# The first tile of a field-interaction kernel: K's loads behind POOL's count of gathers, four turns a block later

## The chip, the cores and the metric

One core of a Trainium2 chip runs the program. The time is device microseconds of one execution; runs of the same kernel agree within about one per cent. The engines are TensorE (PE, with PEld for its weight loads), VectorE (DVE), ScalarE (ACT), GpSimd (POOL) and SyncE (SP, which only issues transfers here).

## What is computed

A batch of 1024 samples, 32 id fields each. Every id picks a row of 64 floats from its field's table; each of the 496 pairs of fields gives one number through a 64 x 64 matrix of its own; those and 16 dense features go through a three-layer network.

```python
e = jnp.stack([tbl_0[ids[:, 0]], ..., tbl_31[ids[:, 31]]], axis=1)
p = e[:, ROW_IDX]
q = e[:, COL_IDX]
z = jnp.einsum('bne,hne,bnh->bn', p, kernel, q)
h = jnp.concatenate([z, dense_ctx], axis=1)
h = jnp.maximum(h @ W_top1 + b_top1, 0.0)
h = jnp.maximum(h @ W_top2 + b_top2, 0.0)
y = h @ W_top3
```

## The kernel before

Everything is float32. The batch is cut into 8 tiles of 128 samples. For each tile POOL issues 32 indirect transfers (gathers), one per field, that write `emb` (samples on partitions). PE turns `emb` in parts, two fields at a time, into PSUM, and DVE copies a turned part to `emb_t` (embedding on partitions). K, the 496 matrices, lies in SBUF as `k_sb`, ordered by 32 blocks; SP loads it once, in 16 loads of two blocks and 512 KB each.

A tile's work is 32 blocks. In block n PE multiplies turned fields with K into `u_ps`, DVE multiplies the result with the other field's values, and ACT (with DVE for four slots) adds up a straight block (`prod_s`), or PE adds up a turned one (`prod_t`, by `pick_sums`). `u_ps` has three slots, used in rotation by turns and blocks alike in the order that `slot_uses` writes down; `SLOT_USE` numbers the uses. PE raises `slot_filled` when a use is filled and waits for `slot_emptied` of the use three before; DVE raises `slot_emptied` when it has read one. Parts are numbered as in `FIRST_PARTS`: part 0 is field pairs 0 to 3 (gathers 0 to 7), parts 1 to 6 two pairs each (four gathers). A block can start when the parts that it reads are copied (`turned`): in the first tile block 2 needs part 1, block 4 part 2, block 8 part 3, block 12 part 4, block 18 part 5, block 24 part 6.

POOL's gathers are held back. In the first tile the first 16 are issued at once, and some later ones wait for an emptied use (`FIRST_GATHERS`: gather 16 for part 1's copy, 18 for block 2, 20 for part 2, 23 for block 4, 24 for block 5, 27 for part 3, 29 for block 6, 31 for block 7). In later tiles a gather waits until PE has filled a certain block (`GATHER_AT`; the first of tile 1 wait for block 6 of the first tile, the eighth for block 10), and behind each stands a nop that counts up `issued`; from block 11 on PE waits for that count so that gathers due five blocks before are out.

SP issues, in this order, the ids of the first tile, the identity, the other ids, K's 16 loads, then `pick_sb`, the dense features and the network's weights. The lines of the loads before are 312 to 320; PE's turns are line 491, its blocks 510 (turned) and 517 (straight), DVE's copies 408 and its products 421 (turned) and 434 (straight), POOL's gathers 299 and their nops 304.

Of the kernel before, what the change touches and what calls it, by code (L numbers as in the profile page):

```python
# [27 lines left out]
BANK = SLOTS * EMBED  # L28
# [41 lines left out]
FIRST_PARTS = [(0, 4), (4, 6), (6, 8), (8, 10), (10, 12), (12, 14), (14, 16)]  # L70
# [29 lines left out]
def gather_at(t, f):  # L100

    early = f < len(GATHER_AT)
    return (t - 1) * NB + GATHER_AT[f] if early else t * NB + OWN_GATHER_AT[f - len(GATHER_AT)]
# [56 lines left out]

K_PER_LOAD = 2

K_WITH_PART = [4, 6, 8, 10, 12, 14, 16]

FIRST_TURN_AT = {0: 0, 2: 1, 4: 2, 6: 3, 10: 4, 16: 5, 21: 6}
EARLY_TURN_AT = 27
TURN_AT = {5: 1, 13: 2}

# [1 line left out]
def slot_uses():  # L172

    uses = []
    for t in range(TILES):
        for n in range(NB):
            if t == 0 and n in FIRST_TURN_AT:
                uses.append(("turn", 0, FIRST_TURN_AT[n]))
            uses.append(("u", t, n))
# [10 lines left out]
def used(t, n):  # L190

    return SLOT_USE["u", t, n] + 1
# [20 lines left out]
def build(nc, ids, tables, k_pairs, dense, w1, b1, w2, b2, w3, ident, pick, out):  # L213
    with ExitStack() as ctx:
        def sb(name, shape, dt=F32):
            return ctx.enter_context(nc.sbuf_tensor(name, shape, dt))

        def sem(name):
            return ctx.enter_context(nc.semaphore(name))

        k_sb = sb("k_sb", [P, NB * BANK])
# [28 lines left out]
        first_gathered = [sem(f"first_gathered{p}") for p in range(len(FIRST_PARTS))]  # L250
        gathered = [[sem(f"gathered{b}_{p}") for p in range(len(PARTS))] for b in range(EMBS)]
        k_loaded = [sem(f"k_loaded{c}") for c in range(NB // K_PER_LOAD)]
        issued = sem("issued")
        slot_filled = sem("slot_filled")
        slot_emptied = sem("slot_emptied")
        summed_v = sem("summed_v")
# [18 lines left out]
        last = TILES - 1  # L275
# [8 lines left out]
        @block.gpsimd  # L284
        def _(pool):
            pool.wait_ge(first_ids_loaded, 16)
            for t in range(TILES):
                if t == 1:
                    pool.wait_ge(ids_loaded, 16)
                for f in range(FIELDS):  # L290
                    parts = PARTS if t else FIRST_PARTS
                    part = next(p for p, (_, stop) in enumerate(parts) if f < 2 * stop)
                    arrived = gathered[t % EMBS][part] if t else first_gathered[part]

                    if t > 0:
                        pool.wait_ge(slot_filled, used(*divmod(gather_at(t, f), NB)))
                    elif f in FIRST_GATHERS:
                        pool.wait_ge(slot_emptied, SLOT_USE[FIRST_GATHERS[f]] + 1)
                    nc.gpsimd.indirect_dma_start(  # L299
                        emb[t % EMBS][:, f * EMBED:(f + 1) * EMBED], None, tables[f],  # L300
                        bass.IndirectOffsetOnAxis(ap=ids_sb[:, t, f:f + 1], axis=0),
                    ).then_inc(arrived, 16)
                    if t > 0:
                        pool.nop().then_inc(issued, 1)

        @block.sync
        def _(sp):
            by_tile = ids.rearrange("(t p) f -> p t f", p=P)
            sp.dma_start(ids_sb[:, 0], by_tile[:, 0]).then_inc(first_ids_loaded, 16)
            sp.dma_start(id_sb[:], ident).then_inc(id_loaded, 16)  # L310
            sp.dma_start(ids_sb[:, 1:], by_tile[:, 1:]).then_inc(ids_loaded, 16)
            c = 0
            for p, stop in enumerate(K_WITH_PART):
                while c < stop:
                    if c == 1 or (c > 1 and c == K_WITH_PART[p - 1]):
                        first, last = FIRST_PARTS[p]
                        sp.wait_ge(first_gathered[p], 16 * 2 * (last - first))
                    cols = slice(c * K_PER_LOAD * BANK, (c + 1) * K_PER_LOAD * BANK)
                    sp.dma_start(k_sb[:, cols], k_pairs[:, cols]).then_inc(k_loaded[c], 16)
                    c += 1  # L320
            sp.dma_start(pick_sb[:], pick).then_inc(pick_loaded, 16)
            for t in range(TILES):
                sp.dma_start(h0[t][:, STRAIGHT:], dense[bass.ts(t, P), :]).then_inc(dense_loaded, 16)
            sp.dma_start(w1_sb[:], w1.rearrange("(c p) n -> p c n", p=P)).then_inc(weights_loaded, 16)
            sp.dma_start(w2_sb[:], w2.rearrange("(c p) n -> p c n", p=P)).then_inc(weights_loaded, 16)
            sp.dma_start(w3_sb[:], w3).then_inc(weights_loaded, 16)
            sp.dma_start(b1_sb[:], b1).then_inc(weights_loaded, 16)
            sp.dma_start(b2_sb[:], b2).then_inc(weights_loaded, 16)
            for t in range(TILES):
                sp.wait_ge(y_copied, t + 1)  # L330
                sp.dma_start(out[:, bass.ts(t, P)], y_row[:, bass.ts(t, P)]).then_inc(stored, 16)
            sp.wait_ge(stored, 16 * TILES)
# [68 lines left out]
        def _(dve):  # L401
            def copy_turned(t, part):
                at = SLOT_USE["turn", t, part]
                dve.wait_ge(slot_filled, at + 1)
                first, last = FIRST_PARTS[part] if t == 0 else PARTS[part]

                turned_half = u_ps[at % USLOTS][:].rearrange("p (h m b) -> p m h b", h=HALVES, b=P // 2)
                nc.vector.tensor_copy(emb_t[t % 2][:, first:last, :].rearrange("p m (h b) -> p m h b", h=HALVES),  # L408
                                      turned_half[:, :last - first]).then_inc(slot_emptied, 1)

            def multiply(t, n):
                at = SLOT_USE["u", t, n]
                dve.wait_ge(slot_filled, at + 1)
                u = u_ps[at % USLOTS][:].rearrange("p (h x) -> p h x", h=HALVES)
                if TURNED[n]:
                    at = t * NT + T_INDEX[n]
                    if at >= TRING:
                        dve.wait_ge(picked, at - TRING + 1)
                    (_, i0, _, _), = BLOCKS[n]
                    low = emb_t[t % 2][:, i0 // 2:i0 // 2 + LOW, :].rearrange("p k b -> p (k b)")  # L420
                    done = nc.vector.tensor_tensor(  # L421
                        prod_t[at % TRING][:].rearrange("p (h x) -> p h x", h=HALVES), u,
                        low.unsqueeze(1).to_broadcast([P, HALVES, BANK]), ALU.mult)
                else:
                    at = t * NS + S_INDEX[n]
                    if at >= SRING:

                        dve.wait_ge(summed_a, at - SRING + 1)
                        dve.wait_ge(summed_v, at - SRING + 1)
                    product = prod_s[at % SRING][:].rearrange("p (h x) -> p h x", h=HALVES)  # L430
                    for _, i0, w, s in BLOCKS[n]:
                        cols = slice(s * EMBED, (s + w) * EMBED)
                        low = emb[t % EMBS][:, i0 * EMBED:(i0 + w) * EMBED]
                        done = nc.vector.tensor_tensor(  # L434
                            product[:, :, cols], u[:, :, cols],
                            low.unsqueeze(1).to_broadcast([P, HALVES, w * EMBED]), ALU.mult)
                done.then_inc(slot_emptied, 1)
# [10 lines left out]
            for t in range(TILES):  # L448
                for n in range(NB):
                    if t == 0 and n in FIRST_TURN_AT:  # L450
                        copy_turned(0, FIRST_TURN_AT[n])
                    multiply(t, n)
# [17 lines left out]
        def _(pe):  # L470
# [142 lines left out]
            for t in range(TILES):  # L613
# [3 lines left out]
                for n in range(NB):  # L617
                    if t == 0 and n in FIRST_TURN_AT:
                        turn_part(0, FIRST_TURN_AT[n])
                    block_u(t, n)  # L620
# [79 lines left out]
```

## Time and profile before

| | us |
| --- | --- |
| median of three runs | 534.22 (529.22 to 534.97) |
| the profiled execution | 531.64 |
| its span | 529.8 |
| PE busy in it | 444.2 (84%) |
| DVE busy | 363.9 (69%) |
| ACT busy | 330.0 (62%) |
| POOL busy | 241.9 (46%) |

The span runs from the first instruction to the last; the 1.8 us beside it lie around it. Times in the rows below are microseconds from the span's start. A "busy" time of PE counts matmuls whose ends are modelled. POOL's rows are rough. "issue" is idle time that the profile puts down to nothing; "another core or an unknown queue" or "remote" is a release that the profile can't name.

### The profile page before, as it was taken

Reading aid. Unit: us, or ns where it says so; the run is one execution under the profiler, and the core shown is the slowest. Engines: PE = TensorE matmul, PEld = TensorE weight load, DVE = VectorE, ACT = ScalarE, POOL = GpSimd, SP = SyncE. Lnnn points to the kernel's source line nnn. Section 1 sums busy time; section 2 is a strip of 40 time slices with the busy share of each in tenths; the row PEclk is TensorE's granted clock in tenths of the full one; section 3 lists DMA queues with packets and bytes.
Section 4 is the critical chain, followed back from the end, with each engine's and each line's share of the span. In section 5 each row is a group of like instructions: output and inputs, shape, how many; then the busy total and the mean of one; then the engine's idle time right before and its main releaser. Section 6 shows DMA issues by size and latency. Waiting matters only on the chain.

```text
span 529.8 us, 13543 instructions
## 1 busy us (share of the span) xinstructions
PE 444.2 (84%) x4528; PEld 313.2 (59%) x4528; DVE 363.9 (69%) x479; ACT 330.0 (62%) x2887; POOL 241.9 (46%) x260
## 2 busy tenths in 40 slices
PE   0366469988799898997999898998989988899998
PEld 0244336665565676756656675656757565566866
DVE  0245377966688656975778674986669757598992
ACT  0154266685676666686765955766665956568982
POOL 6557564445624654345634456236543456340000
PEclk9866598998999888998999978998899979899999
DMA  3655711001100101011100011001100110000000
GB/s 72 220 179 182 224 26 20 14 19 21 24 14 14 24 19 19 12 20 23 22 16 19 18 18 24 14 15 21 23 17 13 21 20 20 19 15 7 2 4 0
DMA packets 14566, 19.53 MB, mean 37 GB/s; under 512 B 7193, under 2 KB 7841, under 8 KB 14497
## 3 DMA queue, kind: packets, MB, share of 16 engines
q0 software_dynamic: 8192, 8.40, 8.3%
q1 hardware_dynamic: 6304, 10.27, 6.2%
q8 instruction: 36, 0.59, 0.5%
q14 instruction: 34, 0.27, 0.2%
HBM read 18.65 MB, written 0.00 MB: 35 GB/s over the span
## 4 chain that ended last, share of the span: by engine, by line
PE 58%; issue 22%; POOL 9%; DVE 6%; another core or an unknown queue 4%; DMA 1%; POOLq 0%; ACT 0%; DVEq 0%
PE u_ps L510 19%; PE u_ps L517 18%; PE side_ps L532 11%; POOL emb L299 9%; PE side_ps L566 4%; DVE prod_s L434 4%; PE u_ps L491 2%; PE side_ps L575 1%; DVE h L444 1%; PE u_ps L593 1%; DVE prod_t L421 1%; DVE emb_t L408 1%; PE side_ps L585 1%; DMA emb<-tbl,ids_sb 0%
## 5 line engine op out<-in xcount | busy, mean ns | idle before, releaser
L342 ACT ACTIVATE prod_s<-prod_s 128x64 f32<-128x64 f32 x1408 | 300.1, 319 | 161.2 <-issue 82.9
L299 POOL DMA_INDIRECT emb<-tbl,ids_sb x256 | 241.7, 944 | 236.2 <-PE u_ps L517 136.4
L342 ACT ACTIVATION_READ_ACCUMULATOR prod_s<-prod_s 128x1 f32 x1408 | 269.8, 231 | 23.8 <-issue 23.4
L421 DVE TENSOR_TENSOR prod_t<-u_ps,emb_t 128x1024 f32<-128x1024 f32 x128 | 155.2, 1218 | 96.8 <-remote 57.5
L510 PEld LDWEIGHTS u_ps<-emb_t,k_sb 64*128 64x128 f32 x2048 | 147.9, 204 | 76.0 <-issue 41.2
L510 PE MATMUL u_ps<-emb_t,k_sb 64*128 64x128 f32 x2048 | 162.8, 295 | 31.6 <-issue 15.6
L434 DVE TENSOR_TENSOR prod_s<-u_ps,emb 128x640 f32<-128x640 f32 (+4 forms) x192 | 158.1, 860 | 39.7 <-remote 23.3
L517 PE MATMUL u_ps<-k_sb,emb_t 64*128 64x512 f32 (+4 forms) x768 | 160.1, 508 | 20.5 <-issue 13.3
L517 PEld LDWEIGHTS u_ps<-k_sb,emb_t 64*128 64x128 f32 x768 | 69.2, 203 | 55.4 <-issue 41.0
L532 PE MATMUL side_ps<-prod_t,pick_sb 128*32 128x256 f32 x1024 | 80.9, 387 | 12.7 <-issue 12.0
L532 PEld LDWEIGHTS side_ps<-prod_t,pick_sb 128*32 128x32 f32 x1024 | 37.6, 110 | 42.9 <-issue 27.6
L444 DVE TENSOR_REDUCE h<-prod_s 128x4 f32<-128x256 f32 x128 | 52.2, 408 | 0.0
L408 DVE COPY emb_t<-u_ps 128x512 f32<-128x512 f32 (+2 forms) x28 | 21.3, 761 | 21.2 <-PE u_ps L491 15.8
L566 PEld LDWEIGHTS side_ps<-h_t,w_sb 128*128 128x128 f32 x224 | 31.3, 223 | 6.6 <-ACT h_t L351 4.5
L566 PE MATMUL side_ps<-h_t,w_sb 128*128 128x128 f32 x224 | 34.1, 315 | 0.0
L491 PE MATMUL u_ps<-id_sb,emb 64*128 64x64 f32 x256 | 14.4, 239 | 18.5 <-DMA emb<-tbl,ids_sb 15.8
L491 PEld LDWEIGHTS u_ps<-id_sb,emb 64*128 64x128 f32 x256 | 11.2, 146 | 27.2 <-issue 23.9
L575 PE MATMUL side_ps<-h_t,w_sb 128*128 128x128 f32 x112 | 14.4, 281 | 0.0
L575 PEld LDWEIGHTS side_ps<-h_t,w_sb 128*128 128x128 f32 x112 | 13.0, 191 | 0.8
L356 ACT ACTIVATE h_t<-side_ps,b_sb 128x128 f32<-128x128 f32 x28 | 8.1, 380 | 3.4 <-PE side_ps L566 3.3
L351 ACT ACTIVATE h_t<-side_ps 128x512 f32<-128x512 f32 x7 | 5.7, 808 | 0.0
L585 PE MATMUL side_ps<-h_t,w_sb 128*1 128x128 f32 x32 | 4.8, 272 | 0.5 <-DVE h_t L467 0.5
(23 smaller groups left out, 33.8 us busy)
## 6 DMA issues: line engine op xcount, KB each, us to landing
k_sb<-k_pairs SPq DMA_DIRECT2D x16, 512.0 KB, 4.9
emb<-tbl,ids_sb POOLq DMA_INDIRECT x256
w_sb<-w SPq DMA_DIRECT2D x1, 1024.0 KB
w_sb<-w SPq DMA_DIRECT2D x1, 512.0 KB
h<-dense SPq DMA_DIRECT2D x8, 8.0 KB
out<-y_row SPq DMA_DIRECT2D x8, 0.5 KB
ids_sb<-ids SPq DMA_DIRECT2D x1, 112.0 KB, 2.4
id_sb<-ident SPq DMA_DIRECT2D x1, 64.0 KB, 2.3
```

Of the source, the lines that this page charges most:

```text
L299: nc.gpsimd.indirect_dma_start(emb[t % EMBS][:, f * EMBED:(f + 1) * EMBED], None, tables[f], bass.IndirectOffsetOnAxis(ap=ids_sb[:, t, f:f ...
L342: done = nc.scalar.activation(slot, slot, ACT.Copy, accum_out=acc_ps[:, t % 2, column:column + 1])
L408: nc.vector.tensor_copy(emb_t[t % 2][:, first:last, :].rearrange("p m (h b) -> p m h b", h=HALVES), turned_half[:, :last - first]).then_in ...
L421: done = nc.vector.tensor_tensor(prod_t[at % TRING][:].rearrange("p (h x) -> p h x", h=HALVES), u, low.unsqueeze(1).to_broadcast([P, HALVE ...
L434: done = nc.vector.tensor_tensor(product[:, :, cols], u[:, :, cols], low.unsqueeze(1).to_broadcast([P, HALVES, w * EMBED]), ALU.mult)
L444: nc.vector.tensor_reduce(h0[t][:, column:column + ON_DVE], product[:, cols].rearrange("p (n e) -> p n e", e=EMBED), AX_X, ALU.add,).then_ ...
L491: done = nc.tensor.transpose(u[:, at:at + P // 2], emb[t % EMBS][rows, 2 * m * EMBED:(2 * m + 2) * EMBED], id_sb[rows, rows])
L510: done = nc.tensor.matmul(u[:, half * BANK + d * P:half * BANK + (d + 1) * P], k_sb[rows, n * BANK + d * P:n * BANK + (d + 1) * P], emb_t[ ...
L517: done = nc.tensor.matmul(u[:, half * BANK + s * EMBED:half * BANK + (s + w) * EMBED], emb_t[t % 2][rows, m], k_sb[rows, n * BANK + s * EM ...
L532: done = nc.tensor.matmul(side_ps[quad:quad + QUAD, :T_CHUNKS].rearrange("p c b -> p (c b)"), pick_sb[:, 30 - 2 * place:62 - 2 * place], p ...
L566: done = nc.tensor.matmul(side_ps[:, m], w1_sb[:, c, m * P:(m + 1) * P], h0_t[:, c], start=(c == 0), stop=(c == 3))
L575: done = nc.tensor.matmul(side_ps[:, m], w2_sb[:, c, m * P:(m + 1) * P], h1_t[:, c], start=(c == 0), stop=(c == 3))
```

## The change

K's loads no longer wait for landed parts (`first_gathered`). Each but the first waits for a count, `first_issued`, of gathers of the first tile: load c for `K_BEHIND[c]` of them. The count is raised by a nop that POOL has behind every gather of the first tile, as it already had behind those of later tiles. In the first tile parts 3, 4, 5 and 6 are turned before blocks 7, 11, 17 and 22 instead of 6, 10, 16 and 21. `FIRST_GATHERS` keeps its entries; the use numbers behind them follow the new order.

```diff
-K_WITH_PART = [4, 6, 8, 10, 12, 14, 16]
+K_BEHIND = [0, 2, 4, 6, 9, 10, 13, 14, 17, 18, 21, 22, 25, 26, 29, 30]
-FIRST_TURN_AT = {0: 0, 2: 1, 4: 2, 6: 3, 10: 4, 16: 5, 21: 6}
+FIRST_TURN_AT = {0: 0, 2: 1, 4: 2, 7: 3, 11: 4, 17: 5, 22: 6}
...
+        first_issued = sem("first_issued")
...
-                    if t > 0:
-                        pool.nop().then_inc(issued, 1)
+                    pool.nop().then_inc(issued if t > 0 else first_issued, 1)
...
-            c = 0
-            for p, stop in enumerate(K_WITH_PART):
-                while c < stop:
-                    if c == 1 or (c > 1 and c == K_WITH_PART[p - 1]):
-                        first, last = FIRST_PARTS[p]
-                        sp.wait_ge(first_gathered[p], 16 * 2 * (last - first))
-                    cols = slice(c * K_PER_LOAD * BANK, (c + 1) * K_PER_LOAD * BANK)
-                    sp.dma_start(k_sb[:, cols], k_pairs[:, cols]).then_inc(k_loaded[c], 16)
-                    c += 1
+            for c, gathers in enumerate(K_BEHIND):
+                if gathers > 0:
+                    sp.wait_ge(first_issued, gathers)
+                cols = slice(c * K_PER_LOAD * BANK, (c + 1) * K_PER_LOAD * BANK)
+                sp.dma_start(k_sb[:, cols], k_pairs[:, cols]).then_inc(k_loaded[c], 16)
```

SP's queue at the start of the kernel, before. `first_gathered0` to `first_gathered3` are raised by the landed gathers of parts 0 to 3.

```order
L309 DMA ids_sb<-ids 128x32
L310 DMA id_sb<-ident 128x128
L311 DMA ids_sb<-ids 128x7x32
L319 DMA k_sb<-k_pairs 128x1024
L319 DMA k_sb<-k_pairs 128x1024 [waits first_gathered0]
L319 DMA k_sb<-k_pairs 128x1024 x2
L319 DMA k_sb<-k_pairs 128x1024 [waits first_gathered1]
L319 DMA k_sb<-k_pairs 128x1024
L319 DMA k_sb<-k_pairs 128x1024 [waits first_gathered2]
```

The same place now.

```order
L310 DMA ids_sb<-ids 128x32
L311 DMA id_sb<-ident 128x128
L312 DMA ids_sb<-ids 128x7x32
L317 DMA k_sb<-k_pairs 128x1024
L317 DMA k_sb<-k_pairs 128x1024 [waits first_issued] x15
L318 DMA pick_sb<-pick 128x62
```

The order of the loads is the same; the seven waits on parts became 15 waits on the count.

PE from block 8 to block 12 of the first tile, before. `u_ps0` to `u_ps2` are the three slots; the rows that read `id_sb` are the turn of part 4.

```order
L510 MATMUL u_ps0<-emb_t0,k_sb 128x128 [waits k_loaded4,slot_emptied]
L510 MATMUL u_ps0<-emb_t0,k_sb 128x128 x7
L517 MATMUL u_ps1<-k_sb,emb_t0 128x512 [waits k_loaded4,slot_emptied]
L517 MATMUL u_ps1<-k_sb,emb_t0 128x512
L491 MATMUL u_ps2<-id_sb,emb0 128x64 [waits slot_emptied,first_gathered4]
L491 MATMUL u_ps2<-id_sb,emb0 128x64 x3
L510 MATMUL u_ps0<-emb_t0,k_sb 128x128 [waits k_loaded5,slot_emptied]
L510 MATMUL u_ps0<-emb_t0,k_sb 128x128 x7
L510 MATMUL u_ps1<-emb_t0,k_sb 128x128 [waits slot_emptied,k_loaded5,issued]
L510 MATMUL u_ps1<-emb_t0,k_sb 128x128 x7
L517 MATMUL u_ps2<-k_sb,emb_t0 128x192 [waits slot_emptied,k_loaded6,issued]
```

The same place now.

```order
L507 MATMUL u_ps0<-emb_t0,k_sb 128x128 [waits k_loaded4,slot_emptied]
L507 MATMUL u_ps0<-emb_t0,k_sb 128x128 x7
L514 MATMUL u_ps1<-k_sb,emb_t0 128x512 [waits k_loaded4,slot_emptied]
L514 MATMUL u_ps1<-k_sb,emb_t0 128x512
L507 MATMUL u_ps2<-emb_t0,k_sb 128x128 [waits k_loaded5,slot_emptied]
L507 MATMUL u_ps2<-emb_t0,k_sb 128x128 x7
L488 MATMUL u_ps0<-id_sb,emb0 128x64 [waits slot_emptied,first_gathered4]
L488 MATMUL u_ps0<-id_sb,emb0 128x64 x3
L507 MATMUL u_ps1<-emb_t0,k_sb 128x128 [waits slot_emptied,k_loaded5,issued]
L507 MATMUL u_ps1<-emb_t0,k_sb 128x128 x7
L514 MATMUL u_ps2<-k_sb,emb_t0 128x192 [waits slot_emptied,k_loaded6,issued]
```

Block 10 stands ahead of part 4's turn now and took over its slot; the turn took block 10's. One block, 11, is left between that turn and block 12, which reads part 4.

DVE's copy of part 4 (the COPY row) and its neighbours, before; `prod_t2`, `prod_s1`, `prod_t3` and `prod_t4` take the products of blocks 8 to 11.

```order
L421 TENSOR_TENSOR prod_t2<-u_ps0,emb_t0 128x1024 [waits slot_filled]
L444 TENSOR_REDUCE h0_0<-prod_s0 128x4 [waits slot_emptied]
L434 TENSOR_TENSOR prod_s1<-u_ps1,emb0 128x1024 [waits summed_v,summed_a,slot_filled]
L408 COPY emb_t0<-u_ps2 128x256 [waits slot_filled]
L421 TENSOR_TENSOR prod_t3<-u_ps0,emb_t0 128x1024 [waits slot_filled]
L444 TENSOR_REDUCE h0_0<-prod_s1 128x4 [waits slot_emptied]
L421 TENSOR_TENSOR prod_t4<-u_ps1,emb_t0 128x1024 [waits slot_filled]
```

The same place now.

```order
L418 TENSOR_TENSOR prod_t2<-u_ps0,emb_t0 128x1024 [waits slot_filled]
L441 TENSOR_REDUCE h0_0<-prod_s0 128x4 [waits slot_emptied]
L431 TENSOR_TENSOR prod_s1<-u_ps1,emb0 128x1024 [waits summed_v,summed_a,slot_filled]
L418 TENSOR_TENSOR prod_t3<-u_ps2,emb_t0 128x1024 [waits slot_filled]
L441 TENSOR_REDUCE h0_0<-prod_s1 128x4 [waits slot_emptied]
L405 COPY emb_t0<-u_ps0 128x256 [waits slot_filled]
L418 TENSOR_TENSOR prod_t4<-u_ps1,emb_t0 128x1024 [waits slot_filled]
```

The copy moved behind block 10's product and block 9's reduction. POOL's order of gathers is unchanged; a nop follows each of the first 32 now.

## Rows read from the trace of the kernel before

**Rows 1.** Busy time by stretch: length, each engine, granted PE clock, DMA share, GB/s.

```profile
14.86:93.55 78.69, 48.90 (x404) 34.06 (x406) 40.65 (x56) 36.45 (x320) 44.49 (x48) 0.74 0.47 142
93.55:153.71 60.16, 52.75 (x570) 37.40 (x570) 45.41 (x59) 40.84 (x364) 30.19 (x32) 0.97 0.10 19
```

**Rows 2.** Chain that ended last, first 40 us: start, length, what.

```profile
11.57 2.43 DMA emb<-tbl,ids_sb
...
15.55 8.16 another core or an unknown queue
...
36.38 2.94 another core or an unknown queue
...
39.35 1.24 DVE prod_t L421
```

**Rows 3.** PE in order of time, first tile: start, length, line, operation.

```profile
15.61 3.66 PE L517 MATMUL u_ps<-k_sb,emb_t 64*128 64x192 f32 x16 [0.78 <-issue]
20.92 0.34 PE L491 MATMUL u_ps<-id_sb,emb 64*128 64x64 f32 x4 [1.66 <-DMA emb<-tbl,ids_sb]
...
42.73 1.94 PE L510 MATMUL u_ps<-emb_t,k_sb 64*128 64x128 f32 x16
...
46.13 0.30 PE L491 MATMUL u_ps<-id_sb,emb 64*128 64x64 f32 x4
47.76 1.16 PE L510 MATMUL u_ps<-emb_t,k_sb 64*128 64x128 f32 x16 [1.33 <-issue]
...
61.96 2.06 PE L517 MATMUL u_ps<-k_sb,emb_t 64*128 64x192 f32 x6 [0.24 <-issue]
```

**Rows 4.** POOL in order of time, the 1st, 12th, 16th, 17th, 24th, 39th and 40th gather.

```profile
2.71 1.08 POOL L299 DMA_INDIRECT emb<-tbl,ids_sb  x1 [2.25 <-DMA ids_sb<-ids]
...
16.56 0.95 POOL L299 DMA_INDIRECT emb<-tbl,ids_sb  x1 [0.30 <-issue]
...
21.56 0.94 POOL L299 DMA_INDIRECT emb<-tbl,ids_sb  x1 [0.30 <-issue]
27.42 0.94 POOL L299 DMA_INDIRECT emb<-tbl,ids_sb  x1 [4.91 <-DVE emb_t L408]
...
37.06 0.94 POOL L299 DMA_INDIRECT emb<-tbl,ids_sb  x1 [0.31 <-issue]
...
58.32 0.94 POOL L299 DMA_INDIRECT emb<-tbl,ids_sb  x1 [0.30 <-issue]
62.41 0.94 POOL L299 DMA_INDIRECT emb<-tbl,ids_sb  x1 [3.14 <-remote]
```

**Rows 5.** DVE in order of time: copies of parts 1 and 4, products of blocks 10, 12.

```profile
26.73 0.41 DVE L408 COPY emb_t<-u_ps 128x256 f32<-128x256 f32 x1
...
54.95 0.42 DVE L408 COPY emb_t<-u_ps 128x256 f32<-128x256 f32 x1 [4.42 <-remote]
62.17 1.23 DVE L421 TENSOR_TENSOR prod_t<-u_ps,emb_t 128x1024 f32<-128x1024 f32 x1 [6.80 <-remote]
...
64.77 1.28 DVE L434 TENSOR_TENSOR prod_s<-u_ps,emb 128x384 f32<-128x384 f32 x2
```

**Rows 6.** SP's issues in order of time: K's sixteen loads, first to last.

```profile
2.15 51.44 SPq L319 DMA_DIRECT2D k_sb<-k_pairs  x16
```

**Rows 7.** Busy time by stretch, columns as in rows 1.

```profile
24.00:25.00 1.00, 0.00 (x0) 0.00 (x0) 1.00 (x2) 0.00 (x0) 0.00 (x0) 0.50 1.00 404
50.80:61.90 11.10, 3.87 (x18) 2.86 (x18) 0.42 (x1) 2.34 (x14) 6.61 (x7) 0.50 0.63 173
```

**Rows 8.** Chain that ended last: two nops of POOL's sequencer behind tile 1's gathers.

```profile
46.53 0.02 POOLq L304
...
47.08 0.02 POOLq L304
```

**Rows 9.** POOL and DVE in order of time, in the second tile.

```profile
119.54 0.94 POOL L299 DMA_INDIRECT emb<-tbl,ids_sb  x1 [0.30 <-issue]
...
121.68 1.22 DVE L421 TENSOR_TENSOR prod_t<-u_ps,emb_t 128x1024 f32<-128x1024 f32 x1 [3.44 <-PE u_ps L510]
```

## The prediction

> **What bounds the kernel now.** I read four views in this order: the stretches tile by tile, the chain of waits through the first stretch, then POOL, PE and DVE in order of time, and last SP's issues. The stretches run from the copy of a tile's first turned part to the same copy of the next tile. The first takes 78.69 us, the next 60.16 [rows 1]; so the first tile loses about 18.5 us against the steady pace, and all that the change touches lies in the first 62 us of a span of 529.8. PE is granted 0.74 of its clock there on the mean, 0.97 in the next [rows 1].
>
> The chain says where the 18.5 us lie. It starts on POOL: gathers follow one another every 1.25 us (0.94 of work and 0.30 between), the eighth starts at 11.57, so ends at 12.51, and its part has landed at 14.0 [rows 2, 4]. Then come two stops that the chain gives to "another core or an unknown queue": 15.55 to 23.71, and 36.38 to 39.32 [rows 2]. In both PE's rows are over before: blocks 0 and 1 start at 15.61 and take 3.66, to 19.27 [rows 3]. So DVE waits for a block that PE seems to have done. Both stops end soon after POOL's last gather before a pause: the gather at 21.56 ends at 22.50 and DVE goes on 1.2 us later; the one at 37.06 ends at 38.00, and DVE goes on 1.3 later [rows 2, 4]. A third stop covers 50.79 to 61.96: in 11.10 us PE has 18 matmul records, where block 10 alone has 16, and part 4's copy comes only at 54.95 and block 10's product at 62.17, with 4.42 and 6.80 us of waiting [rows 3, 5, 7]. POOL works through that stretch until 59.26, when it stops for 3.14 us for a fill of PE's [rows 4].
>
> None of this is a wait for K. On PE's side only two waits end with a transfer, the first part's at 14.0 and part 1's at 20.92 [rows 2, 3], both gathers; the second lies under the stop that lasts to 23.71. No PE row in the first tile is released by a K load.
>
> **SP: sixteen loads on another count.** Removed are seven groups of loads behind landed parts; added are 15 waits on `first_issued`, and on POOL one nop behind each of 32 gathers. What does a nop count? In tile 1, whose gathers have such nops already, two that follow one another fire at 46.53 and 47.08 [rows 8], 0.55 us apart, while POOL's rows do a gather per 1.25 us; and tile 1's seventh gather has its row at 58.32 [rows 4], its first seven and a half us earlier, near 50.8, behind both nops. So the nop counts an instruction that POOL's sequencer has handed on, ahead of the work. I take 0.55 us a count, from 2.43, where the ids are in [the gather's row starts at 2.71, rows 4]: counts 2, 4, 6, 9, 10, 13, 14 at about 3.1, 4.2, 5.3, 6.9, 7.5, 9.1 and 9.7. The other bound is POOL's 1.25 us a gather: 5.0 to 20.0 for the same seven. Either way loads 1 to 3, issued after 14.0 before, go early, and loads 4 to 7 as well by the first bound. Loads 8 to 15 come with gathers 17 to 30, whose own waits on emptied slots are as before: by the POOL rows (the 17th gather starts at 27.42) the last is issued near 44 to 48 instead of 53.1, which is 2.15 + 51.44 less half a microsecond [rows 6]. Pick, dense, weights and biases behind them on SP move up by the same 5 to 9 us; nobody waits for them before tile 1. Price of the loads themselves: none removed, none added, and nobody waited for them: **0**. The nops: 32 sequencer steps that fit inside 1.25 us of POOL work each: **0**; with that cover gone 32 x 0.02 = 0.6 us.
>
> What the early loads cost the gathers: K moves at about 404 GB/s [rows 7], so 512 KB take 1.3 us and eight loads 10.4, to about 14.5 when started at 3 to 4. Beside loads 1 to 3 the twelfth gather, which ends at 17.5, was usable on PE at 20.92: 3.4 us instead of the first part's 14.0 - 12.5 = 1.5 [rows 2 to 4]. So the first part lands between 14.0 and 12.5 + 3.4 = 15.9, or, held until the loads' end plus those 3.4, 17.9. Turn (0.7), copy (0.7) and block 0 (2.1) follow; DVE needs block 0 by 23.71. Free until 20.2, so **0** of 0 to 3.9 us, under the stop's cover. If the stop did not exist, the delay would cost up to 3.9, but then there would be far more to win (first rival). Part 1 in return lands near 19.1 instead of 20.9: 0 as well, since DVE copies it after block 1, at 26.73 [rows 5].
>
> **The turns.** Parts 3 to 6 (four, not three) are turned before blocks 7, 11, 17, 22 instead of 6, 10, 16, 21. Nothing is added: the same four transposes, one copy of 0.41 us and one slot use each. What changes is the order around each. Block 8 needs part 3. Before, it waited for part 3's copy behind block 5's product; now block 6's product (1.22) stands between. Block 5's product ends at 39.35 + 1.24 = 40.59 [rows 2]; plus 1.22, a reduction partly beside it (0.3) and 0.41 gives 42.5, and block 8's matmuls start at 42.73 before [rows 3]: **0**. Block 12 needs part 4, turned before block 11 now. Before, the copy came at 54.95 and block 10's product at 62.17 [rows 5]; now the order is block 10, then the copy. If the late end stays at 62.2, block 12 starts after 62.17 + 1.23, a reduction of some 0.3 and the copy's 0.42, so at 64.1, instead of going on at 61.96 [rows 3], and its product slips by about 1.3 us from 64.77 [rows 5]. But block 10's fill now stands ahead of the turn in PE's row: it no longer waits for block 8's slot (47.76 before, now right after block 9, near 46.3 [rows 3]), so 16 matmuls are out of the way 1.5 us earlier. I set **+1.3 - 1.5 = -0.2**, bounds -1.5 and +1.9. Block 18 has the same pattern without a stop that long: 0 to +0.6. For block 24 two blocks still lie between turn and use: 0.
>
> **The sum:** 0 + 0 + 0 - 0.2 + 0.3 = +0.1 on a profiled execution of 531.64 (span 529.8). That execution stands 2.6 below the median of the runs, 534.22 (529.22 to 534.97). I take **532**, which lies between the two. About 1%, 5.3 us, is what a measurement of this kernel can tell from no change.
>
> **Rivals.** First, **the stops come from K's bursts**, and then moving them gains. For it: the first stop begins while loads 1 to 3 travel, the second while loads 8 and 9 do. Against it: with K long loaded, DVE waits 3.44 us at 121.68, again 1.2 us after POOL's fourth gather in a row ends (120.48) [rows 9]; and the third stop outlasts K's loads. If it holds, block 0's product starts at 17.7 instead of 23.74, part 1's copy binds next near 20.9 (landing 19.1, turn, two products) against 26.73: 6.0, plus the second stop's 2.9: 531.6 - 8.9 = **522.7**. The Trainium skill (SBUF — State Buffer, section Who interferes with whom) speaks against this rival: DMA traffic and compute engines use separate ports and do not slow one another. By that rule the gain would be 0; rows 9 agree with it in so far as a stop stands there without K.
>
> Second, slower: **POOL's long row of gathers is no longer broken.** Before, it ended at 59.26 because the eighth gather of tile 1 waits for block 10's fill, which came at 62.2 [rows 4, 5]; the next stretch has four gathers, then six. Now block 10 is filled ahead of part 4's turn, so that gather and the next can be issued while POOL still works, and PE's crawl goes on with it. In the crawl PE makes about 18 records in 11.1 us [rows 7], a block per 10 us where the steady pace is 60/32 = 1.9; so each further 1.25 us gather in the row costs about 1.0 us. Four more make 536, ten more 542; from six on it is beyond 1%. I price it at seven: **538.6**.
>
> Third, **the count does not do what it says**: it counts handed-on gathers, so that eight loads and not four start ahead of the first part. This I hold likely, but by the bounds above it costs nothing while the stop to 23.71 stands, and 531.6 + 3.9 = **535.5** at the most if the first part comes late and the stop moves with it.
>
> **How the numbers follow.** Forecast 532 (within 527 to 537): 0.52. First rival: 0.26. Second: 0.16. Third with its full price: 0.06, inside 1%. So faster by over 1%: 0.26, within 1%: 0.58, slower: 0.16. The range leaves out the lower half of the first rival and some of the second's upper end: 521 to 540.
>
> **What would show it.** K's 16 issues should span 2.2 to about 44 to 48, with eight of them before 10 us (by 1.25 us a count: four before 11). The first turn on PE may start at 14 to 18, part 1's turn no later than block 1. DVE's first product should still start near 23.7, 1.2 us after POOL's sixteenth gather; the second stop should still end near 39.3. Block 10's product should come ahead of part 4's copy, both near 62 to 64. The stretches of the later tiles should stay at 60 us. It is wrong if DVE's first product starts below 20 us (first rival), or if POOL's row of gathers from 40.8 runs past 62 with PE still crawling (second).

## The result and the profile after

The changed kernel takes **538.3 us** (median of 10 runs, 535.76 to 541.44), the kernel before 531.89 on the same chip (10 runs, 528.48 to 539.51): a ratio of **1.0125** (95% interval 1.0082 to 1.0168). It is slower, where no change was forecast; the time lies inside the range of 521 to 540. Single executions of one kernel spread over 1 to 2 per cent here, so times are compared by medians, and a trace shows one execution. The profiled execution takes 538.57 us, its span is 536.8 instead of 529.8.

Stretches of the changed kernel, from the copy of a tile's first part to that of the next, columns as in rows 1. They answer to [rows 1]:

```profile
18.29:100.08 81.79, 47.13 (x404) 32.97 (x406) 40.87 (x56) 36.13 (x321) 42.10 (x45) 0.81 0.32 91
100.08:162.51 62.43, 54.82 (x570) 39.28 (x570) 45.26 (x59) 40.84 (x364) 30.20 (x32) 0.92 0.09 18
```

The first tile's first copy is 18.29 - 14.86 = 3.43 us late, and the second tile's 100.08 - 93.55 = 6.53. That is nearly the whole 7.0 by which the span grew. The later tiles differ by up to 2.3 us each between the two traces, to both sides, and leave 0.4 in the sum. So in this pair of traces the loss is made in the first tile.

SP's issues of K in the changed kernel, the first eight, then all sixteen (answers to [rows 6]):

```profile
2.15 8.00 SPq L317 DMA_DIRECT2D k_sb<-k_pairs  x8
```

```profile
2.15 43.26 SPq L317 DMA_DIRECT2D k_sb<-k_pairs  x16
```

Eight loads are out at 10.15: the count runs ahead of POOL's work, as forecast. What they do to the gathers stands in two stretches, first of the changed kernel and then of the kernel before:

```profile
3.00:16.00 13.00, 0.00 (x0) 0.00 (x0) 0.00 (x0) 0.00 (x0) 9.96 (x11) 1.00 1.01 347
23.00:28.00 5.00, 0.24 (x6) 0.05 (x2) 2.71 (x5) 1.39 (x14) 0.00 (x0) 1.00 0.03 7
```

```profile
3.00:14.00 11.00, 0.00 (x0) 0.00 (x0) 0.00 (x0) 0.00 (x0) 8.33 (x9) 1.00 0.36 82
```

From 3 to 16 us the DMA engines are full, at 347 GB/s. In the chain of the changed kernel the eighth gather now takes 5.16 us to land instead of 2.43 [rows 2], and the two stops follow later:

```profile
11.66 5.16 DMA emb<-tbl,ids_sb
...
18.98 6.29 another core or an unknown queue
...
36.66 4.19 another core or an unknown queue
```

DVE of the changed kernel in order of time: block 0's product, the copy of part 1, block 10, the copy of part 4, block 12, block 21, the copy of part 6, blocks 22, 23 and 24. The second, fourth, third and fifth of them answer to [rows 5]:

```profile
25.29 2.48 DVE L431 TENSOR_TENSOR prod_s<-u_ps,emb 128x384 f32<-128x384 f32 x4 [6.31 <-remote]
...
28.02 0.41 DVE L405 COPY emb_t<-u_ps 128x256 f32<-128x256 f32 x1
...
63.64 1.23 DVE L418 TENSOR_TENSOR prod_t<-u_ps,emb_t 128x1024 f32<-128x1024 f32 x1 [5.95 <-remote]
...
65.11 0.42 DVE L405 COPY emb_t<-u_ps 128x256 f32<-128x256 f32 x1
...
67.74 1.29 DVE L431 TENSOR_TENSOR prod_s<-u_ps,emb 128x384 f32<-128x384 f32 x2 [1.09 <-issue]
...
86.94 1.22 DVE L418 TENSOR_TENSOR prod_t<-u_ps,emb_t 128x1024 f32<-128x1024 f32 x1 [2.92 <-remote]
88.08 0.41 DVE L405 COPY emb_t<-u_ps 128x256 f32<-128x256 f32 x1
88.41 1.21 DVE L431 TENSOR_TENSOR prod_s<-u_ps,emb 128x1024 f32<-128x1024 f32 x1
90.53 1.23 DVE L418 TENSOR_TENSOR prod_t<-u_ps,emb_t 128x1024 f32<-128x1024 f32 x1 [0.90 <-PE u_ps L507]
...
94.94 1.29 DVE L431 TENSOR_TENSOR prod_s<-u_ps,emb 128x384 f32<-128x384 f32 x2 [2.85 <-PE u_ps L514]
```

The kernel before, blocks 21 and 24:

```profile
84.73 1.23 DVE L421 TENSOR_TENSOR prod_t<-u_ps,emb_t 128x1024 f32<-128x1024 f32 x1 [3.06 <-PE u_ps L517]
...
88.46 1.27 DVE L434 TENSOR_TENSOR prod_s<-u_ps,emb 128x384 f32<-128x384 f32 x2
```

Read against the kernel before, the delay is 1.3 us at the copy of part 1 (28.02 against 26.73) and 1.5 at block 10 (63.64 against 62.17). At block 21 it is 2.2 (86.94 against 84.73): the stop there ends 1.3 us behind a row of five gathers on POOL in both kernels, and that row ends at 85.6 instead of 83.4. At block 24 the delay is 6.5 (94.94 against 88.46), so the largest step lies between block 21 and block 24. PE shows what happens between block 21 and block 24; first the kernel before, then the changed one, each in order of time:

```profile
81.90 1.93 PE L517 MATMUL u_ps<-k_sb,emb_t 64*128 64x512 f32 x4
83.60 1.20 PE L510 MATMUL u_ps<-emb_t,k_sb 64*128 64x128 f32 x16
84.73 1.94 PE L532 MATMUL side_ps<-prod_t,pick_sb 128*32 128x256 f32 x32
86.60 1.13 PE L517 MATMUL u_ps<-k_sb,emb_t 64*128 64x192 f32 x8
```

```profile
82.76 0.45 PE L488 MATMUL u_ps<-id_sb,emb 64*128 64x64 f32 x4
83.95 1.13 PE L514 MATMUL u_ps<-k_sb,emb_t 64*128 64x512 f32 x4 [0.74 <-issue]
88.42 2.08 PE L507 MATMUL u_ps<-emb_t,k_sb 64*128 64x128 f32 x16 [3.34 <-DVE prod_t L418]
90.42 3.40 PE L529 MATMUL side_ps<-prod_t,pick_sb 128*32 128x256 f32 x32
93.75 1.13 PE L514 MATMUL u_ps<-k_sb,emb_t 64*128 64x192 f32 x8
```

Before, PE fills blocks 22 and 23 (81.90, 83.60) and is at the sums (84.73) while DVE stands still until 84.73. After, it turns part 6, fills block 22 and then waits 3.34 us for block 21's product. Block 23 and the sums come only behind that product, and slowly: 2.08 and 3.40 us instead of 1.20 and 1.94. The granted clock of the same work, after and before:

```profile
88.40:93.70 5.30, 5.28 (x48) 3.18 (x48) 2.78 (x4) 2.58 (x24) 0.00 (x0) 0.52 0.06 11
```

```profile
84.70:88.50 3.80, 3.80 (x59) 2.70 (x58) 3.77 (x5) 2.81 (x28) 1.42 (x2) 1.00 0.06 11
```

Why block 23 waits follows from the three slots: the fill of use number x waits until use x - 3 is emptied. The row of uses around it, before and after:

```
before  u20  turn6  u21    u22  u23     u23 takes turn6's slot: free when part 6 is copied
after   u20  u21    turn6  u22  u23     u23 takes u21's slot: free when block 21 is multiplied
```

So two theories went to the chip. **A:** two separate costs, the late first part (1.5) and part 6's place in the ring of slots (4 to 5). **B:** everything is the early loads. Further rivals stand with the runs.

### The profile page after: what moved, and what is told of

It is laid out like the page before. It is cut to its first block, busy times and chain, and to the rows that moved or that the text cites. A ratio compares the mean times of both kernels' runs of the same rounds, so it can differ in the third digit from the quotient of the medians.

```text
span 536.8 us, 13575 instructions
## 1 busy us (share of the span) xinstructions
PE 439.9 (82%) x4528; PEld 310.7 (58%) x4528; DVE 363.9 (68%) x479; ACT 329.3 (61%) x2887; POOL 242.0 (45%) x260
## 4 chain that ended last, share of the span: by engine, by line
PE 55%; issue 19%; DVE 11%; another core or an unknown queue 7%; POOL 5%; ACT 1%; DMA 1%; POOLq 0%; DVEq 0%
PE u_ps L507 19%; PE u_ps L514 16%; PE side_ps L529 12%; DVE prod_s L431 6%; POOL emb L301 5%; PE side_ps L563 4%; DVE prod_t L418 3%; DVE h L441 2%; PE u_ps L488 2%; ACT prod_s L339 1%; DMA emb<-tbl,ids_sb 1%; DVE emb_t L405 1%; PE side_ps L582 1%; PE side_ps L572 1%
## 5 line engine op out<-in xcount | busy, mean ns | idle before, releaser
L339 ACT ACTIVATION_READ_ACCUMULATOR prod_s<-prod_s 128x1 f32 x1408 | 269.6, 232 | 23.9 <-issue 23.7
L507 PEld LDWEIGHTS u_ps<-emb_t,k_sb 64*128 64x128 f32 x2048 | 146.2, 203 | 82.5 <-issue 48.5
L507 PE MATMUL u_ps<-emb_t,k_sb 64*128 64x128 f32 x2048 | 161.8, 296 | 35.6 <-issue 17.9
L431 DVE TENSOR_TENSOR prod_s<-u_ps,emb 128x640 f32<-128x640 f32 (+4 forms) x192 | 158.2, 860 | 47.4 <-remote 22.5
L514 PE MATMUL u_ps<-k_sb,emb_t 64*128 64x512 f32 (+4 forms) x768 | 156.3, 501 | 20.6 <-issue 11.1
L514 PEld LDWEIGHTS u_ps<-k_sb,emb_t 64*128 64x128 f32 x768 | 67.1, 199 | 53.3 <-issue 37.3
L529 PEld LDWEIGHTS side_ps<-prod_t,pick_sb 128*32 128x32 f32 x1024 | 39.6, 114 | 41.9 <-issue 26.5
L563 PEld LDWEIGHTS side_ps<-h_t,w_sb 128*128 128x128 f32 x224 | 29.8, 215 | 6.7 <-ACT h_t L348 4.5
L563 PE MATMUL side_ps<-h_t,w_sb 128*128 128x128 f32 x224 | 32.6, 305 | 0.0
L572 PE MATMUL side_ps<-h_t,w_sb 128*128 128x128 f32 x112 | 14.4, 281 | 0.0
L572 PEld LDWEIGHTS side_ps<-h_t,w_sb 128*128 128x128 f32 x112 | 13.0, 191 | 0.8
```

Source lines behind the costliest of these rows:

```text
L339: done = nc.scalar.activation(slot, slot, ACT.Copy, accum_out=acc_ps[:, t % 2, column:column + 1])
L431: done = nc.vector.tensor_tensor(product[:, :, cols], u[:, :, cols], low.unsqueeze(1).to_broadcast([P, HALVES, w * EMBED]), ALU.mult)
L507: done = nc.tensor.matmul(u[:, half * BANK + d * P:half * BANK + (d + 1) * P], k_sb[rows, n * BANK + d * P:n * BANK + (d + 1) * P], emb_t[ ...
L514: done = nc.tensor.matmul(u[:, half * BANK + s * EMBED:half * BANK + (s + w) * EMBED], emb_t[t % 2][rows, m], k_sb[rows, n * BANK + s * EM ...
L529: done = nc.tensor.matmul(side_ps[quad:quad + QUAD, :T_CHUNKS].rearrange("p c b -> p (c b)"), pick_sb[:, 30 - 2 * place:62 - 2 * place], p ...
L563: done = nc.tensor.matmul(side_ps[:, m], w1_sb[:, c, m * P:(m + 1) * P], h0_t[:, c], start=(c == 0), stop=(c == 3))
```

## The experiments

Ratios are to the kernel before on the same chip. The table gives two marks worked out from each trace (start plus length of DVE's rows): when block 1's product ends, and how long it is from the end of block 21's product to that of block 24. The third column is by how much the first copy of tile 1 ends later than the 94.78 of the first trace of the kernel before.

| kernel | block 1 ends | blocks 21 to 24 | tile 1's copy | ratio (95%) |
|---|---|---|---|---|
| before | 26.49 | 3.78 | 0 | 1 |
| before, second trace (e5) | 26.51 | 3.78 | +0.8 | - |
| changed | 27.77 | 8.05 | +6.5 | 1.0125 (1.0082 to 1.0168) |
| changed, again (e9) | 27.82 | 8.58 | +8.2 | 1.0175 (1.0117 to 1.0232) |
| K alone (e1) | 27.91 | 3.78 | +2.4 | 1.0015 (0.9982 to 1.0048) |
| turns alone (e2) | 26.68 | 8.30 | +6.9 | 1.0066 (1.0041 to 1.0091) |
| part 6 alone (e3) | 26.82 | 8.42 | +5.9 | 1.0045 (1.0012 to 1.0077) |
| changed, part 6 back (e4) | 28.01 | 3.78 | +2.6 | 1.0041 (1.0006 to 1.0076) |
| K alone, four early (e6) | 26.52 | 3.78 | +0.2 | 1.0013 (0.9976 to 1.0051) |
| changed, sums sooner (e8) | 26.89 | 4.78 | +1.9 | 1.0051 (1.0014 to 1.0089) |
| changed, both mended (e12) | 26.75 | 3.79 | +1.2 | 1.0039 (0.9999 to 1.0079) |

**e1, K alone.** The changed kernel with the old row of turns:

```
-FIRST_TURN_AT = {0: 0, 2: 1, 4: 2, 7: 3, 11: 4, 17: 5, 22: 6}
+FIRST_TURN_AT = {0: 0, 2: 1, 4: 2, 6: 3, 10: 4, 16: 5, 21: 6}
```

> K's loads on the count, all turns where the kernel before has them. Theory A (two separate costs: the early loads hold the first part back, the late turn of part 6 stops PE's work ahead): DVE's first product at 25.2 instead of 23.7, block 24's product at 90.0 instead of 88.5, the early copy of tile 1 at about 95, so 1.5 us over the kernel before, a ratio of 1.003. Theory B (K alone: whatever moves all later work is the early loads): 6.4 us over, ratio 1.012. Theory C (the early loads cost nothing, as forecast): ratio 1.000.

DVE's first product starts at 25.43, block 1 ends 1.4 us late, and blocks 21 to 24 take what they took before. At 1.0015 theory B (1.012) is out. The trace's 2.4 us at tile 1 is 0.9 more than A's 1.5, about what two traces of the kernel before differ by (0.8).

**e2, turns alone.** The kernel before with the new row (the same two lines, the other way round).

> The four later turns, K's loads as in the kernel before. Theory A: DVE's first product stays at 23.7; block 23's product waits for PE behind block 21's product, block 24 comes 4 to 5 us later than 88.5, so 4 to 5 us over the kernel before, ratio 1.008 to 1.010. Theory B: ratio 1.000. The forecast (turns worth -0.2): ratio 1.000.

The larger half is here: the first product at 23.22 as before, blocks 21 to 24 in 8.30 us. In time it is 0.66%, 3.5 us, a little under A's 1.008, which the interval holds; the forecast's -0.2 is out. Block 24 comes at 95.31, 6.9 us late where A said 4 to 5, because block 21 is 2.3 late already (87.07), with K's loads as before. At block 21 the loads alone (e1) come 2.4 late, the turns alone 2.3, both together 2.2: these delays do not add, and which edit makes them is not shown.

**e3, part 6 alone.** The kernel before with `21: 6` changed to `22: 6`.

> The kernel before, with part 6 alone turned a block later. Theory A (of the turns it is part 6, through the slot that block 23 needs): block 24's product 4 us after 88.5, ratio 1.007 to 1.009. Rival D (each later turn costs its 1 to 2 us, by its own block's wait for the copy): at most 1.5 us, ratio at most 1.003, and the larger share stays with parts 3 to 5.

PE shows the same picture as the changed kernel, with K and parts 3 to 5 as before (answers to the rows from 82.76 above):

```profile
82.48 1.13 PE L517 MATMUL u_ps<-k_sb,emb_t 64*128 64x512 f32 x4 [0.90 <-issue]
87.48 2.08 PE L510 MATMUL u_ps<-emb_t,k_sb 64*128 64x128 f32 x16 [3.86 <-DVE prod_t L421]
89.48 3.64 PE L532 MATMUL side_ps<-prod_t,pick_sb 128*32 128x256 f32 x32
93.06 1.25 PE L517 MATMUL u_ps<-k_sb,emb_t 64*128 64x192 f32 x8
```

The step from 3.78 to 8.42 us is part 6's alone: rival D is out by the trace. The ratio, 1.0045, is below A's 1.007 to 1.009, and its interval (1.0012 to 1.0077) also holds D's 1.003: here the trace decides, not the time.

**e4, part 6 back.** The changed kernel with `22: 6` changed to `21: 6`.

> The changed kernel with part 6 alone turned before block 21 again. Theory A: of the 6.5 us between the copies of tile 1's first part, 4 to 5 come back: about 1.5 to 2.5 us over the kernel before, ratio 1.003 to 1.005; PE fills blocks 22 and 23 while DVE is stopped until block 21's product. Theory B or rival D: 5 us or more stay, ratio 1.009 or more.

It came out nearly as A said: 1.0041, and 2.6 us left at tile 1 (A: 1.5 to 2.5). PE of this kernel, from block 22 on:

```profile
84.33 1.13 PE L514 MATMUL u_ps<-k_sb,emb_t 64*128 64x512 f32 x4 [0.43 <-issue]
86.39 1.25 PE L507 MATMUL u_ps<-emb_t,k_sb 64*128 64x128 f32 x16 [0.93 <-issue]
87.57 1.93 PE L529 MATMUL side_ps<-prod_t,pick_sb 128*32 128x256 f32 x32
89.43 1.13 PE L514 MATMUL u_ps<-k_sb,emb_t 64*128 64x192 f32 x8
```

Block 23 stands under the stop again, with no wait for block 21, and the sums take 1.93.

**e8, the sums sooner.** Another way to the same place: part 6 stays late, but PE does the first tile's first sums (3.40 us of the path) behind block 21's fill, where it would wait.

```
-                    if n == SUMS_AT:
+                    if n == (SUMS_AT if t > 0 else SUMS_AT - 2):
```

> The changed kernel, with the first tile's first sums of products put behind block 21 instead of block 23 on PE, all else unchanged. Theory A (block 24 is late because blocks 22, 23 and these sums are done after block 21's product instead of under the stop before it): the sums' 3.4 us leave the path, block 24's product comes 2.5 to 3.5 us earlier than 94.9, ratio 1.005 to 1.008. Rival F (block 24 is late because its part is turned and copied late): it stays at 94.9, ratio 1.012.

```profile
80.66 1.57 PE L529 MATMUL side_ps<-prod_t,pick_sb 128*32 128x256 f32 x16
...
85.47 1.06 PE L529 MATMUL side_ps<-prod_t,pick_sb 128*32 128x256 f32 x11 [0.35 <-issue]
86.46 0.34 PE L488 MATMUL u_ps<-id_sb,emb 64*128 64x64 f32 x4
86.63 1.08 PE L514 MATMUL u_ps<-k_sb,emb_t 64*128 64x512 f32 x4
87.54 1.06 PE L507 MATMUL u_ps<-emb_t,k_sb 64*128 64x128 f32 x16
88.44 1.03 PE L514 MATMUL u_ps<-k_sb,emb_t 64*128 64x192 f32 x8
```

The sums spread over 80.66 to 86.5, in the stretch where DVE is stopped, and block 23 is at 1.06 us again. Blocks 21 to 24 take 3.3 us less than in the changed kernel, as A said (block 24 itself comes 4.6 us earlier, at 90.36, but 0.9 of that is there at block 1 already, which this edit does not touch). Yet part 6 is turned later than there (86.46 against 82.76) and copied nearly as late (the copy ends at 87.81 against 88.49). So a late part is not what holds block 24 (rival F); the work that PE has left when block 21's product comes is.

**e5, the kernel before once more**, unchanged, for a second trace.

> The kernel before, unchanged, for a trace from the chip of these experiments: every theory expects the times of its first trace within what two executions differ by (block 24's product at 88 to 90 us, tile 1's first copy at 93 to 96), and a ratio of 1.000. If its first tile already takes 2 us longer here, the traces of the single edits are to be read against this one.

529.43 us in its one run. Its first tile ends 0.8 us later than in the first trace, its last block 2.2 us sooner. DVE's first product started at 22.30 and not at 23.74, with nothing changed; block 1 ended at 26.51 against 26.49. So the end of block 1 is the firm mark of the first stop, and the first product is not.

**e6, four early.** The kernel of e1, with loads 4 to 7 behind the landed first part:

```
-                if gathers > 0:
+                if 0 < c < 4 or c > 7:
                     sp.wait_ge(first_issued, gathers)
+                elif c == 4:
+                    sp.wait_ge(first_gathered[0], 128)
```

> The turns of the kernel before; loads 0 to 3 on the count, loads 4 to 7 behind the landed first part, 8 to 15 on the count. Theory A (the first part is late because eight loads, not four, travel beside its gathers, and that delay moves the first stop): the first part's copy at 14.9 to 15.8 instead of 17.9, DVE's first product back at 23.2 to 23.9, ratio 1.000 or below. Rival E (the early loads cost nothing by themselves; what differs in the run with K alone comes from the later loads or from the nops): DVE's first product at 25.4 as with all eight early, ratio 1.0015 and more.

From 3 to 16 us this kernel moves 206 GB/s, and PE turns the first part at 14.03 (before, 14.14; changed, 17.56):

```profile
3.00:16.00 13.00, 1.19 (x12) 1.03 (x14) 0.69 (x1) 0.00 (x0) 9.95 (x11) 1.00 0.70 206
```

```profile
14.03 0.69 PE L490 MATMUL u_ps<-id_sb,emb 64*128 64x64 f32 x8 [14.03 <-DMA emb<-tbl,ids_sb]
```

The 1.3 us at block 1 and most of the 2.4 at tile 1 are gone: by the trace the eight loads are the cause, against rival E. (DVE's first product came at 21.61, earlier than written; by e5 that mark is not firm.) In time e1 and e6 (1.0015 and 1.0013) do not differ, so what the early loads cost the whole kernel is measured as under 0.5%, no closer.

**e9, the changed kernel once more.**

> The changed kernel once more, to be held against its two halves. If the halves add up (K alone 1.0015, turns alone 1.0066), 1.008; the first comparison said 1.0125 (1.0082 to 1.0168). Theory A expects 1.008 to 1.012 and again 6 to 7 us at block 24 of the first tile; above 1.012 the two halves would have to make each other worse.

1.0175, and 8.2 us at block 24 and at tile 1, both above what A expected. The two intervals of the changed kernel overlap from 1.0117 to 1.0168; the two halves add to 1.0081. In the traces the halves add to more than the whole (2.4 + 6.9 = 9.3 against 6.5 and 8.2). That the times of the halves add to less is not explained.

**e12, both mended.** The kernel of e6 with parts 3 to 5 late and part 6 at block 21 (`7: 3, 11: 4, 17: 5, 21: 6`).

> The changed kernel with both named costs taken out and all else kept: loads 4 to 7 behind the landed first part, and part 6 turned before block 21 again; parts 3 to 5 stay a block later, loads 1 to 3 and 8 to 15 stay on the count. Theory A (the loss is the late first part and part 6's slot): DVE's first product at 23 to 24 or sooner, block 24 at 88.5 to 89.5, ratio 0.998 to 1.003. Rival H (parts 3 to 5, the later loads or the nops carry a share of the whole's 1.0125 to 1.0175 that single edits don't show): block 24 above 91, ratio 1.005 and more.

Between the two: 1.0039, with 1.0 inside the interval by a hair, and both marks of the table as in the kernel before. Most of the loss is gone with the two costs. Whether parts 3 to 5 carry the rest is not settled: 1.2 us at tile 1 stands against the 0.8 that two traces of the kernel before differ by.

**e7, a pause in POOL's first row.** What the stops themselves follow was the first rival's question. In the kernel before:

```
-FIRST_GATHERS = {16: ("turn", 0, 1), ...
+FIRST_GATHERS = {12: ("u", 0, 0), 16: ("turn", 0, 1), ...
```

> The kernel before, with its thirteenth gather held until block 0's product, which breaks POOL's first row of sixteen gathers into twelve and the rest. Theory P (DVE is stopped while POOL has a row of gathers in hand, and goes on about 1.2 us after its last): block 0's product starts 1.2 us after the twelfth gather's end, near 18.8, or as soon as PE has the block, at 20 at the latest, instead of 23.7. Rival K (the stop comes from the transfer of K): it starts at 23.2 to 23.7 as before, since loads 1 to 3 travel as before. Time: the four held gathers end some 2 us later, so between 4 us faster and 2 us slower, by what the next row of gathers then stops.

POOL's twelfth and thirteenth gather and the end of its next row, then DVE's product of block 0 and the one behind the second stop:

```profile
16.56 0.95 POOL L299 DMA_INDIRECT emb<-tbl,ids_sb  x1 [0.30 <-issue]
21.11 0.94 POOL L299 DMA_INDIRECT emb<-tbl,ids_sb  x1 [3.61 <-DVE prod_s L434]
...
33.59 0.94 POOL L299 DMA_INDIRECT emb<-tbl,ids_sb  x1 [0.30 <-issue]
```

```profile
19.55 2.48 DVE L434 TENSOR_TENSOR prod_s<-u_ps,emb 128x384 f32<-128x384 f32 x4 [4.01 <-remote]
...
36.73 1.29 DVE L434 TENSOR_TENSOR prod_s<-u_ps,emb 128x384 f32<-128x384 f32 x2 [6.66 <-remote]
```

Blocks 0 and 1 end 4.2 and 4.5 us sooner with K's loads 1 to 3 where they were: the first stop follows POOL's row. Then POOL has eleven gathers in a row, to 34.53, and DVE is stopped for 6.66 us until 36.73. Of 4.5 us 0.9 are left at tile 1, and the time is **0.9957** (0.9920 to 0.9993): the one kernel here whose interval lies below 1.

**e10 and e11, the second tile's gathers later**, without and with that pause, in the kernel before:

```
+SECOND_GATHER_AT = [10, 11, 11, 12, 13, 14, 14, 15, 16, 17, 17, 18, 19, 20, 20, 21, 22, 23, 23, 24, 25, 26, 26,
+                    27, 28, 29, 30]
...
+    ahead = SECOND_GATHER_AT if t == 1 else GATHER_AT
-    return (t - 1) * NB + GATHER_AT[f] if early else t * NB + OWN_GATHER_AT[f - len(GATHER_AT)]
+    return (t - 1) * NB + ahead[f] if early else t * NB + OWN_GATHER_AT[f - len(GATHER_AT)]
```

> The kernel before, with the second tile's gathers that run in the first tile tied to fills four blocks later at first (blocks 10 to 30 instead of 6 to 29), the last one a block later. Theory P (DVE and PE stand still while POOL has a long row in hand): the row that began at 40.8 now ends with the first tile's last gather at 50.5, block 10's product starts near 52 instead of 62.2, and most of these 10 us are kept: tile 1's first copy at 84 to 88, ratio 0.981 to 0.989. Rival G (the stops follow the number of gathers, wherever they stand): what is saved at block 10 is lost again by block 27, ratio 0.997 to 1.003.

> The same, with the pause after the twelfth gather added. If the gain of the pause (0.9 us at the end of the first tile, 0.9957 in time) adds to that of the later gathers, 0.978 to 0.986; if the pause only shifts gathers into the next row, no more than without it.

POOL's row of e10 ends and starts again, and DVE does block 10 and copies tile 1's first part:

```profile
50.15 0.94 POOL L301 DMA_INDIRECT emb<-tbl,ids_sb  x1 [0.30 <-issue]
53.85 0.94 POOL L301 DMA_INDIRECT emb<-tbl,ids_sb  x1 [2.75 <-PE u_ps L512]
```

```profile
53.11 1.23 DVE L423 TENSOR_TENSOR prod_t<-u_ps,emb_t 128x1024 f32<-128x1024 f32 x1 [1.90 <-PE u_ps L512]
...
91.07 1.23 DVE L410 COPY emb_t<-u_ps 128x1024 f32<-128x1024 f32 x1 [0.88 <-PE u_ps L493]
```

Block 10 starts at 53.11, 2 us after the row's end at 51.09 and 9.1 sooner than before, and the copy comes only 2.5 sooner. Block 31 ends 1.5 sooner. The ratio is 0.9964 (0.9927 to 1.0002), with the pause 0.9991 (0.9958 to 1.0025), so the pause adds nothing there. So my expectation of 0.981 to 0.989 failed and rival G nearly held: the stops go where the gathers go.

## Why the prediction was wrong

**The bound: right.** The time lies in the first tile's stops, and these follow POOL's rows of gathers (e7). The first rival is refuted twice: by e7, and by the changed kernel itself, in which eight loads are done by 16 us and the first stop still lasts to 25.29. The Trainium skill's rule that DMA traffic and compute engines use separate ports (SBUF — State Buffer, section Who interferes with whom) agrees with that.

**The count: right.** By 0.55 us a count the eighth load was to go at about 9.7; its issue ended at 10.15, and the last one at 45.41, inside 44 to 48. The nops show no cost: e6 has them, and its tile 1 comes 0.2 us late. One reading beside it was off without effect: `pick_sb` is wanted in the first tile already, by PE's first sums (84.73 before).

**"Free until 20.2, so 0 of 0 to 3.9 us, under the stop's cover": wrong, by 1.3 to 1.5.** The first part was on PE at 17.56, inside the forecast's 15.9 to 17.9, and block 0 was filled before 23.7. But the stop does not end at a fixed time for whatever is ready. My reading, not tested by itself: PE and DVE go on in it slowly (block 0's product started at 22.30 in e5 and at 21.61 in e6, before POOL's sixteenth gather had ended at 22.4 to 22.5), and what they have not got through by then comes after it. The third rival named this, with 3.9; the runs give 1.3 to 1.5 (block 1's end in the changed kernel, e1, e4 and e9; 0.4 in e8, which has the same eight loads, so the size is not firm).

**Blocks 8 and 12: right in the sum.** Block 8 came at 50.82 instead of 46.43 and block 12 2.97 us late, both more than written. But block 10 stood 1.47 late and block 13 1.48: nothing of it outlasts the third stop. No run moves parts 3 and 4 alone, so the -0.2 itself is not measured. The prediction also took the 18 records of [rows 7] for block 10's; they are block 11's sixteen and two of block 12, while block 10's sixteen start at 47.76 [rows 3].

**Block 18: 0 to +0.6 written.** It came 2.23 late, 0.75 more than block 13. In the unchanged kernel's second trace (e5) that step is 0.50, so a cost of part 5 is not shown.

**"For block 24 two blocks still lie between turn and use: 0": the step that failed.** It cost 4.3 us (8.05 - 3.78), two thirds of the loss at tile 1. The step counted the blocks between a turn and its reader, and not the slots: moved behind block 21, the turn gave block 23 the slot of a product that itself stands behind a stop. From that product's end PE needs 0.25 + 2.00 + 3.33 = 5.58 us to block 24's fill; before, 0.64. About 2.3 of it is the clock: block 23 and the sums take 5.33 us there (88.42 to 93.75), 3.00 before (83.60 to 86.60).

**The second rival: not seen.** POOL's long row has fifteen gathers before (40.84 to 59.26) and after (42.36 to 60.81), though block 10 did come ahead of part 4's turn on PE (46.66 and 52.19); in no run is it longer. That this rival's price, 538.6, stands beside the measured 538.3 is luck.

By place in the trace: 1.5 us up to block 13, 0.75 from there to block 18, 4.3 between blocks 21 and 24, 6.5 in all at tile 1, against the +0.1 forecast. The 4.3 is part 6's by e3, e4 and e8. The 2.2 before it has no such test: e1 against e6 ties as much to the eight loads, but e2 has as much without them. A slower time was in the range only because rivals with another mechanism reached that far.

## What to carry to other kernels

When a step moves past others in a ring of buffers, write down the row of uses before and after, and for each later use whose buffer it now takes; the step's own reader is one of several that wait. Work that lies under a stall is cover only while it can start: ask of each block which event frees its place, and whether that event is in front of the stall or behind it. Ask what a count counts: here POOL's nops counted what was handed on (0.55 us a count) and not what was done (1.25 us a gather), so the loads tied to them started ahead of the gathers that they were meant to follow.

## What the runs showed of the hardware

TensorE's clock about doubled the price of the wait. After 3.34 us without a matmul (granted clock 0.80 from 82 to 85 us, 0.73 in the gap), the same sums took 3.40 us at a granted 0.52 (near its lower level, 1.2 GHz) that take 1.94 at 1.00 (2.4 GHz).

While POOL has a long row of gathers in hand, PE stands as well as DVE: in the kernel before it has 18 matmul records in 11.10 us [rows 7], and in e4 between 82 and 87 us each fill is preceded by 0.43 to 1.29 us of "issue". What comes late there seems to be the signal of a fill rather than its matmuls: block 10's start at 47.76 [rows 3], but DVE's product and POOL's fortieth gather, which wait for that fill, start at 62.17 and 62.41, and in the changed kernel at 63.64 and 63.88 with the matmuls at 46.66. PE's ends are modelled, so its rows alone do not settle this. A pause in the row moves the end of the stop (e7), fewer gathers early move it to other blocks (e10). The Trainium skill (SBUF — State Buffer, section Who interferes with whom) names DVE and GpSimd as the pair that can block each other at a shared port, and says that at the ports PE never waits on anyone; with PE standing too in this trace, that port is not enough to account for it. What it is that the gathers hold has not been tried and stays open.

With 347 GB/s in flight the eighth gather took 5.16 us from its start to its landing; with 82 GB/s, before, 2.43. With four early loads (e6, 206 GB/s) the first part was back on PE at 14.03.
